# Cross attention and expert layer on one core: softmax of a batch moved into the next batch's first pass, fewer spare products, fewer small steps

### What does this kernel compute?

```python
h = tanh(txt_proj[:, None] + feat_proj[:, :, None] + b)   # one tanh per token, key and feature
rho = einsum('bftd,d->bft', h, w) + (1 - qm) * NEG
att = softmax(rho)
txt_h = einsum('bft,btd->bfd', att, ctx)
w_s = tanh(txt_h @ Wcw.T + bcw); b_s = tanh(txt_h @ Wcb.T + bcb)
x = x + w_s * features + b_s                              # features = layernorm(x)
logits = layernorm(x) @ gate_w.T + gate_b                 # top expert, its probability
out = relu(buf[e] @ w1[e] + b1[e]) @ w2[e] + b2[e]        # rows of expert e, up to its capacity
x = x + top_prob * out
```

### What does the change do?

The exponent of a batch's scores and the sums over keys (`attend`) stand in the first pass of the next batch's loop, behind its keys; so do the raw logits of TensorE. Passes after the first run five products that write a bank nobody reads, where twelve ran. The reciprocal square root takes one cubic and one quadratic step in place of three quadratic ones, a comparison and a product are one instruction, and the token numbers are written once by GpSimd at the start.

```diff
-            pool.iota(tokid[:, :], pattern=[[P, NI]], base=0, channel_multiplier=1,
+            pool.iota(x_all[:, :, :, D + 3], pattern=[[S, B], [P, NI]], base=0, channel_multiplier=1,
...
                         some_keys(bb, k0, g, range(G))
+                        if bb > 0:
+                            with act.If(g < 1):
+                                score_exp(bb - 1)
...
-                if 1 <= bb:
-                    score_exp(bb - 1)
                 if 2 <= bb:
                     gate_exp(bb - 2)
...
-                for _ in range(3):
-                    chain.link(dve.tensor_tensor(t0, y, y, ALU.mult))
-                    chain.link(dve.scalar_tensor_tensor(t1, t0, -0.5, v, ALU.mult, ALU.mult))
-                    chain.link(dve.scalar_tensor_tensor(y, t1, 1.5, y, ALU.add, ALU.mult))
+                chain.link(dve.tensor_tensor(t0, y, y, ALU.mult))
+                chain.link(dve.tensor_tensor(t1, t0, v, ALU.mult))
+                chain.link(dve.scalar_tensor_tensor(t0, t1, -10.0 / 3.0, t1, ALU.add, ALU.mult))
+                chain.link(dve.scalar_tensor_tensor(y, t0, 5.0, y, ALU.add, ALU.mult))
+                chain.link(dve.tensor_tensor(t0, y, y, ALU.mult))
+                chain.link(dve.scalar_tensor_tensor(t1, t0, -0.5 * 0.375 ** 3, v, ALU.mult, ALU.mult))
+                chain.link(dve.scalar_tensor_tensor(y, t1, 1.5 * 0.375, y, ALU.add, ALU.mult))
...
-            def score_rows(n, k0):
+            def score_rows(bb, n, k0):
                 with dve.Fori(0, n) as g:
                     rows_of_group(k0 + g)
+                    if 0 < bb < B - 1:
+                        with dve.If(g < 1):
+                            attend(ep, bb - 1)
...
-                dve.tensor_copy(x_all[:, bb, :, D + 3], tokid[:, :])
...
-                ep.link(dve.tensor_tensor(eq[:, :, :], lg[:, :, :], top_wide, ALU.is_equal))
-                ep.link(dve.tensor_tensor(eq[:, :, :], eq[:, :, :], erev[:, None, :].broadcast_to([P, NI, E]), ALU.mult))
+                dve.wait_ge(s_lgd, bb + 1)
+                ep.link(dve.scalar_tensor_tensor(eq[:, :, :], lgd[bb % 2][:, :, :], 0.0,
+                                                 erev[:, None, :].broadcast_to([P, NI, E]), ALU.is_equal, ALU.mult))
...
-                ep.link(dve.tensor_scalar(pos[:, 3, :], tokid[:, :], float(S), None, ALU.add))
-                ep.link(dve.tensor_copy(tokid[:, :], pos[:, 3, :]))
...
             for bb in range(B - 2):
-                end = score_rows(*key_groups(bb))
+                end = score_rows(bb, *key_groups(bb))
                 if 1 <= bb:
-                    attend(ep, bb - 1)
+                    read_raw(bb + 1)
...
-                read_raw(bb + 2)
-
-            end = score_rows(*key_groups(B - 2))
+
+            end = score_rows(B - 2, *key_groups(B - 2))
+            read_raw(B - 1)
             n, k0 = key_groups(B - 1)
-            attend(ep, B - 3)
...
+            def spare_products(times):
+
+                for c in range(times):
+                    pe.matmul(bankA[1], W_high[:, c % DC, 0:P], xnT_high[:, c % DC, :],
+                              start=(c == 0), stop=(c == times - 1))
...
                         key_products(k0 + g, True)
+                        if bb + 2 < B:
+                            pe.wait_ge(s_tfree, (bb + 3) * DC)
+                            project_chunk(0)
+                        if bb > 0:
+                            raw_logits(bb + 1)
                     with pe.Else():
                         key_products(k0 + g, False)
-                    if bb + 2 < B:
-                        pe.wait_ge(s_tfree, (bb + 3) * DC)
-                        project_chunk(0)
+                        if bb + 2 < B:
+                            spare_products(5)
                     tokens_first(k0 + g, g)
...
-                raw_logits(bb + 2)
             scores(B - 2, n, k0)
```

More of the change, by code:

```diff
@@ L99, in xattn_moe_kernel @@
         ebase = sb("ebase", [P, E])
-        tokid = sb("tokid", [P, NI])
         ln_st = sb("ln_st", [P, B, NI, 6])
@@ L653, in _ @@
             n, k0 = key_groups(B - 1)
-            score_exp(B - 3)
             gate_exp(B - 4)
@@ L1089, in _ @@
             read_counts(B - 2)
-            end = score_rows(n, k0 + APART)
+            end = score_rows(B - 1, n, k0 + APART)
             shift_scores(ep, B - 1, end)
```

### What did one profiled run look like?

One profiled execution on the slowest core, in us unless ns is written; L12 is line 12 of the kernel. 1 busy time (PEld: TensorE's weight loads), 2 busy tenths in 40 slices (PEclk: granted clock), 3 DMA queues, 4 the chain that ended last, 5 costly groups with the idle time before them and its releaser, 6 DMA issues.

```text
span 1158.3 us, 20071 instructions
## 1 busy us (share of the span) xinstructions
PE 1071.9 (93%) x5921; PEld 853.9 (74%) x5922; DVE 663.2 (57%) x1372; ACT 576.7 (50%) x924; POOL 104.4 (9%) x207
## 2 busy tenths in 40 slices
PE   6999989998866499999999999999999999999995
PEld 4665546664422478888899998899999999988994
DVE  6863517670571656576574447676444644676864
ACT  3477998989697334334333333443332333345441
POOL 1000002220234100010010001001000100100101
PEclk9999999999967699999999999999999999999998
DMA  9840002210221532252342225334222522253430
GB/s 298 302 177 1 37 1 74 74 73 0 74 110 69 198 130 87 95 193 75 109 135 94 72 72 202 116 109 153 73 79 88 182 75 73 90 187 109 153 110 23
DMA packets 79514, 126.55 MB, mean 109 GB/s; under 512 B 7765, under 2 KB 40661, under 8 KB 79473
## 3 DMA queue, kind: packets, MB, share of 16 engines
q1 hardware_dynamic: 69025, 100.01, 25.5%
q0 software_dynamic: 8336, 26.01, 6.1%
q10 hardware_dynamic: 2112, 0.01, 0.1%
HBM read 91.62 MB, written 37.90 MB: 112 GB/s over the span
## 4 chain that ended last, share of the span: by engine, by line
PE 76%; DVE 10%; ACT 4%; issue 4%; DMA 2%; ACTq 1%; POOL 1%; DVEq 1%; SPq 0%; POOLq 0%
PE PS L1499 30%; PE PS L1548 28%; PE PS L1269 7%; PE PS L1367 4%; ACT h_ring L603 4%; PE PS L1312 2%; PE PS L1352 1%; DMA wc_col<-in_L_xattn_Wcb_dram 1%; PE PS L1475 1%; DMA xin<-dispatched 1%; DVE x_all L1037 1%; DVE xnT_high L876 1%; PE PS L1249 1%; DVE xnT_low L869 1%; DVE featT L886 1%
## 5 line engine op out<-in xcount | busy, mean ns | idle before, releaser
L700 ACT ACTIVATE relu_out<-PS,b1T 128x512 f32<-128x512 f32 (+1 forms) x256 | 137.4, 580 | 438.8 <-PE PS L1499 371.6
L603 ACT ACTIVATE h_ring<-featT,txtT 128x512 f32<-128x512 f32 (+1 forms) x400 | 247.3, 708 | 21.6 <-PE PS L1367 21.1
L1499 PE MATMUL PS<-xh,w1h 128*128 (+2 forms) x704 | 234.0, 332 | 8.0 <-DVE xl L1152 3.6
L1499 PE MATMUL PS<-xh,w1l 128*128 (+2 forms) x704 | 233.7, 332 | 0.0
L1499 PE MATMUL PS<-xl,w1h 128*128 (+2 forms) x704 | 233.3, 331 | 0.0
L1131 DVE CAST hh<-relu_out 128x512 fp32r<-128x512 f32 x192 | 82.2, 428 | 257.7 <-ACT relu_out L700 257.7
L1548 PE MATMUL PS<-w2h,hh 128*128 128x512 f32 x506 | 202.3, 400 | 0.0
L1548 PE MATMUL PS<-w2l,hh 128*128 128x512 f32 x506 | 198.0, 391 | 0.0
L1548 PE MATMUL PS<-w2h,hl 128*128 128x512 f32 x506 | 197.5, 390 | 0.0
L1499 PEld LDWEIGHTS PS<-xh,w1h 128*128 128x128 f32 x704 | 133.1, 189 | 17.6 <-issue 10.5
L1499 PEld LDWEIGHTS PS<-xl,w1h 128*128 128x128 f32 x704 | 133.0, 189 | 6.7
(11 more groups left out here) (216 smaller groups left out, 1103.9 us busy)
## 6 DMA issues: line engine op xcount, KB each, us to landing
w1s<-in_L_ffn_w_dram SPq DMA_DIRECT2D x64, 512.0 KB, 4.4
w2s<-in_L_ffn_w_dram SPq DMA_DIRECT2D x64, 512.0 KB, 3.6
dispatched<-blank POOLq DMA_DIRECT2D x1, 10320.0 KB, 33.0
xin<-dispatched SPq DMA_DIRECT2D x7, 1290.0 KB, 7.8
x_all<-in_x_dram SPq DMA_DIRECT2D x8, 1024.0 KB, 13.7
out_dram<-x_all SPq DMA_DIRECT2D x8, 1024.0 KB, 4.7
b2wide<-in_L_ffn_b_dram SPq DMA_DIRECT2D x8, 256.0 KB, 8.0
xin<-dispatched SPq DMA_DIRECT2D x5, 258.0 KB, 4.0
```

Source lines behind the costliest of these rows:

```text
L603: ins = act.activation(h_ring[:, slot, c, :].rearrange("p k s -> p (k s)"), featT[bb % 2][:, c, :], ACT.Tanh, bias=txtT[:, c, bb, col])
L700: ins = act.activation(relu_out[:, f, cols], src, ACT.Relu, bias=b1T[:, ds(j * QF + f, 1)])
L1499: ins = pe.matmul(dst, wt[k][:, c, f * P:(f + 1) * P], xt[:, ds(e % 2, 1), c, a:z].rearrange("p k n -> p (k n)"), start=(c == 0 and m == 0 ...
```

### How fast was the old version?

| | before |
|---|---|
| median of 3 runs | 1159.8 us (1159.79 to 1162.91) |
| profiled execution, its time | 1160.03 us |
| profiled execution, its span | 1158.3 us |
| TensorE busy | 1071.9 us (93%) |
| VectorE busy | 663.2 us (57%) |
| ScalarE busy | 576.7 us (50%) |
| mean granted TensorE clock | 0.968 |

### Did it help?

Change in run time: -0.32%.

| | before | after |
|---|---|---|
| median of 11 runs each | 1161.14 us | 1157.18 us |
| lowest to highest | 1157.87 to 1162.91 | 1154.97 to 1160.59 |
| ratio, 95% interval | | 0.9968 (0.9955 to 0.9981) |
| profiled execution, its time | 1160.03 us | 1158.24 us |

The change gained 0.32%, some 4 us, where 15.5 were forecast. The page of the changed kernel: busy time and share of TensorE and ScalarE, and the granted clock in 40 slices of 29 us.

What follows compares the result with a forecast made beforehand. One chain handed between VectorE, TensorE and ScalarE once per batch bounds the attention part. Four batches winning 1.5 us each (6.0), two ends (3.4), 3.0 after batch 5, epilogues 2.3 and 0.8: 15.5 us, 1159.8 to about 1145, range 1137 to 1156.

Steps and rivals of the forecast that it cites:

- Running five spare products where twelve ran: Last pass of a batch on TensorE: five products take about 1.24 us, twelve 2.97; 1.7 us off the chain.
- strongest way to slower: Middle passes: TensorE busy only some 56% of 9.9 us, clock falls, every boundary doubles; about 1195 us, chance 0.12.
- Six small steps on VectorE: VectorE ahead of the scaled rows: 1.2 us less, counted as 0.7 because the features still wait for the projection.
- Raw logits in the first pass: TensorE's raw logits leave a place hidden behind VectorE and enter the first pass, on the chain: 0.9 us more.
- After batch 5: TensorE's 1.97 us wait for logit rows and 1.03 us of raw logits ahead of the keys go: 3.0 us won.
- the epilogues at the end: Ends of the last batches: two epilogues in a row win 2.3 us, the last one 0.8.

### Why was the prediction wrong?

**The main cause.** Running five spare products where twelve ran was to win 1.7 us at each of six ends of batches, 10.2 us in all, two thirds of the forecast. It won nothing that the times show, and in the traced executions of the changed kernel it cost about 5 us, mainly because TensorE's clock fell at the ends of batches. With twelve products put back into the changed kernel, and nothing else, the clock stayed at 1.00 through batches 1 to 5, the attention stretch (from the first batch's repeated products to the last scaled rows) took 303.75 us in place of 308.5 to 308.9, and the whole kernel 1156.35 us against 1157.18. The five products put alone into the kernel before brought the falls of the clock there and gave 1159.97 us against 1161.51, ratio 0.9988 with an interval to 1.0002. That step of the prediction fell in four ways:

- *The clock.* At batch 2's end TensorE now waits 1.40 and 1.41 us for ScalarE's last two keys (0.69 and 1.41 before); from 165 to 170 us it was busy for 2.50 of 5 us, and from 170 to 175 us its granted clock was 0.50, the lower of its two levels (1.2 and 2.4 GHz). The slow stretch reaches into the work that everything waits for: last key 1.89 us (1.04 at full clock), five products 2.43 (1.35), token rows 1.50 (0.80), projection 9.64 (8.46). The windows of the batches behind the first show 0.87 to 0.96, where the kernel before shows 1.00 in three traces. Compared with twelve products the turns of batches 2 to 5 (from one batch's first pass to the next one's) are 2.8, 0.5, 1.2 and 1.1 us longer. That this is the clock and not the shorter pass is shown by adding work: with eight more products between the keys, where TensorE waits anyway, batch 2's turn went from 50.24 to 46.99 us at clock 1.00. What sets off each fall stays open. At batch 4's end it came with TensorE busy for 3.99 of 5 us, behind a gap at the loop's end, and at batch 5's end it stayed with the eight products in place; the kernel before kept 1.00 from 291 to 296 us with 2.86 of 5 us. The prediction named the fall of the clock as its strongest way to slower and priced it as all or nothing, about 1195 us with a chance of 0.12. What came was a part of it: a few slow us at the ends of four batches, in the same windows of both traces.
- *TensorE's sequencer.* At full clock the last pass did get shorter by 1.6 us, the pass's products 1.35 us for 2.97. But ahead of what follows the loop, the projection or the experts' counts, there now is a gap, 0.9 to 1.1 us at full clock, that neither the kernel before nor the twelve products have. My reading is that behind twelve products the loop's end and the loads of the next batch's pass counts were hidden, and behind five they are not; no run takes these away. What the traces show fits it: from the end of the last key to the end of the gap it is 3.0 to 3.3 us wherever there is one, and where the products and the token rows took longer than that (3.7 us with twelve at full clock, 3.9 with five at batch 2's half clock) there is none. So one end with five products, undisturbed, wins 0.6 us against twelve (46.38 to 46.97), not 1.7.
- *What hid under the twelve.* In the kernel before the sums over keys ended just ahead of the token rows. With five products alone they became the limit, and the turn at full clock (batch 4's) won 0.33 us.
- *The count.* Batch 0 has a single pass in this data, so it had no later pass to shorten: 20.14 us from its repeated products to those of batch 1 before, 20.05 after.

**Six small steps on VectorE, forecast 0.7 us per batch.** The steps are gone: from the shift of the scores to the scaled rows 7.23 us became 6.25. But the features that follow wait for the projection, and the gap put that 0.9 us later: VectorE now stands 1.17 us there. From the shift to the next batch's first pass took 16.97 us before and 17.25 after, so nothing of the 0.7 came through in that batch. With twelve products put back, where the projection has no gap ahead of it, it took 16.23 us: there the 0.7 came.

**Raw logits in the first pass, forecast 0.9 us dearer.** Right: 0.79 us of products on the chain, and with them put back between the loops turn 1 fell by 0.83 us.

**After batch 5, forecast 3.0 us, and the epilogues at the end, 2.3 and 0.8.** The wait of 1.97 us ahead of the raw logits is gone, but batch 5's turn fell by only 1.0 us, as a gap of 0.99 us stood at the loop's end and the projection behind it ran partly at the lower clock (9.60 us; with twelve products at full clock the turn fell by 2.1). From the keys of batch 6 to the last scaled rows the change won 1.1 us of 3.1: the shift of batch 6 came 0.5 us later behind its first keys, the epilogue after it was 0.9 us shorter, and the rest 0.7.

**The sum.** In the attention stretch all parts but the five products won 1.5 to 1.9 us (303.75 against 305.26 to 305.63), where the prediction had 5.3 for them, and the five products lost 4.7 to 5.2 where it had 10.2 won. The 5.3 were missed mostly after batch 5 (2.1 us won with twelve products, of 3.0) and at the end (0.9 of 3.1). So the stretch got about 3 us longer in the traced executions, and yet the median fell by 4: what was gained is not what was forecast. In the traces the win lies where the change does nothing. One place is the experts' first products, 32.8 us from the last scaled rows where it was 34.2 to 35.1: one group of 24 products took 5.7 us in place of 7.3, and the clock from 401 to 421 us was 1.00 in place of 0.91. That repeats: the group takes 5.7 in all five traces of the changed kernel and its variants with five products behind the last key, and 7.3 in the five others, twelve products included; why is open. The other is the prelude, the work ahead of the attention, which in the kernel before ran at clock 0.96 in two traces of three. With the prelude at 1.00 the kernel before took 1158.07 us, as the changed kernel in its two traces. Whether the change makes the prelude faster or the runs happened to fall so isn't settled by these traces. The traces of the changed kernel (1158.24 and 1158.14 us) lie 1 us above its median, and that last microsecond they do not explain.

The Trainium skill (TensorE: Matmul & The Clock Gate, "A second HAM failure mode: psum-queue depth-cycling") describes a kernel whose matrix engine idles briefly between groups of products, so often that its clock swings between the two rates, at a loss. The trace agrees at batch 2's end, where pauses of 1.40 and 1.41 us between groups of 1.04 us stand ahead of the fall; at batch 1's end the same pauses left the clock at 1.00. The Trainium skill (Perfetto Trace Analysis, "Sequencer Loop") says that a sequencer pushes engine instructions into a queue and executes control instructions itself; the gap of 0.9 to 1.1 us at a loop's end fits that, but no run here took the control instructions away.

### What carries over to other kernels?

Spare products that look like waste can be paying for the clock and for the sequencer's lead: before cutting them, look at which pauses the cut opens or lengthens, and read the granted clock of the ends of loops, not of the whole span. Where the work is only there to keep the clock, try it where the engine waits (between the keys here) and not on the chain behind the last one; here that held the clock in batch 2, in batch 3 in one kernel of two, and not at batch 5's end. A median that moves the right way proves no step of a forecast: look at whether the time was won in the stretch that the change acts on. When a stretch gets shorter on one engine, look at which work stood just below the old limit; here the projection and the sums over keys each took back what was won.

### What did the runs show of the hardware that wasn't expected?

The falls of the clock repeat: in two traces of the changed kernel the same windows show 0.89, 0.95, 0.94, 0.96 and 0.87. Yet batch 1, with the same pauses of 1.40 and 1.41 us ahead of its last keys as batch 2, kept 1.00 in both (busy 2.11 of 5 us from 119 to 124 us), so a like stretch does not always get the same clock. And in the kernel before a prelude of the same work showed 0.96 in two traces and 1.00 in a third, worth 2.7 us, where the medians of the two kernels differ by 4.
